# Last MoE of a four-block model: preparing the first two expert tiles inside the attention's last steps, and gating the attention rows ahead of the final sum

**Trace summary.** The page is one execution under the profiler, slowest core; times in us unless marked ns, Lnnn a source line. Parts: engine busy times, 40 slices in busy tenths (PEclk is TensorE's granted clock), DMA queues, the critical chain, the costliest instruction groups (busy, mean ns, idle before and its releaser), DMA issues.

```text
span 1667.5 us, 30393 instructions
## 1 busy us (share of the span) xinstructions
PE 1583.8 (95%) x10956; PEld 1263.5 (76%) x10956; DVE 1096.7 (66%) x2085; ACT 988.2 (59%) x2013; POOL 657.5 (39%) x580
## 2 busy tenths in 40 slices
PE   5699999699999999999998998899999999999998
PEld 3256565378888888888886456788888888889787
DVE  5888886478644446444446577988778778776455
ACT  4488888445433335333334766777877777776543
POOL 3333333133435343333332035676464466644000
PEclk8699999799999999999999999999999999999899
DMA  7556664254343433333330013334444344342220
GB/s 221 178 183 200 197 206 150 86 143 114 99 117 103 116 102 112 105 110 109 108 89 4 9 51 124 117 116 126 132 134 134 121 165 151 130 143 65 58 51 26
DMA packets 111046, 196.22 MB, mean 118 GB/s; under 512 B 16721, under 2 KB 59541, under 8 KB 108073
## 3 DMA queue, kind: packets, MB, share of 16 engines
q1 hardware_dynamic: 110802, 194.27, 38.2%
q10 hardware_dynamic: 96, 0.01, 0.0%
HBM read 167.64 MB, written 25.73 MB: 116 GB/s over the span
## 4 chain that ended last, share of the span: by engine, by line
PE 53%; issue 21%; POOL 12%; DVE 8%; ACT 4%; DMA 1%; POOLq 0%; SPq 0%; DVEq 0%; ACTq 0%
POOL e_hidden L1080 12%; PE bank L68 8%; PE bank L69 8%; PE bank L70 8%; PE bank L283 4%; PE bank L321 4%; PE bank L307 3%; PE bank L2127 3%; PE bank L2095 3%; PE bank L2117 1%; PE bank L1385 1%; PE bank L1384 1%; PE bank L1395 1%; ACT b_turned L2201 1%; DVE b_straight L2290 1%
## 5 line engine op out<-in xcount | busy, mean ns | idle before, releaser
L1080 POOL TENSOR_TENSOR e_hidden<-e_gated,e_comb_wide 128x512 f32<-128x512 f32 x132 | 211.3, 1601 | 343.3 <-DVE e_gated L1045 327.8
L917 ACT CAST e_hidden_hi<-e_hidden 128x512 fp32r<-128x512 f32 x132 | 82.0, 621 | 315.4 <-POOL e_hidden L1080 315.4
L1036 DVE TENSOR_TENSOR e_hidden_lo<-e_hidden,e_hidden_hi 128x512 fp32r<-128x512 f32 x132 | 98.1, 744 | 212.0 <-ACT e_hidden_hi L917 212.0
L70 PE MATMUL bank<-e_x_hi,e_weights_lo 128*128 128x512 f32 x520 | 206.8, 398 | 0.0
L68 PE MATMUL bank<-e_x_hi,e_weights_hi 128*128 128x512 f32 x520 | 205.8, 396 | 0.7 <-ACT e_comb_rows L877 0.7
L69 PE MATMUL bank<-e_x_lo,e_weights_hi 128*128 128x512 f32 x520 | 205.7, 396 | 0.0
L2201 ACT ACTIVATE b_turned<-bank,b_swap_bias 64x512 f32<-64x512 f32 x256 | 174.9, 683 | 32.3 <-PE bank L70 28.0
L528 DVE TENSOR_REDUCE a_negmax<-bank 128x2 f32<-128x512 f32 x256 | 164.8, 683 | 32.2 <-PE bank L283 31.4
L2339 POOL TENSOR_TENSOR b_turned<-b_turned,b_rope_q 128x512 f32<-128x512 f32 x64 | 83.0, 1297 | 182.6 <-ACT b_turned L2201 182.6
L424 ACT ACTIVATE a_exp<-bank 128x512 f32<-128x512 f32 x256 | 143.9, 596 | 18.3 <-PE bank L307 9.5
L68 PE MATMUL bank<-e_weights_hi,e_hidden_hi 128*128 128x256 f32 (+1 forms) x528 | 147.8, 280 | 1.7 <-DVE e_hidden_lo L1036 1.7
(11 more groups left out here) (335 smaller groups left out, 4089.1 us busy)
## 6 DMA issues: line engine op xcount, KB each, us to landing
e_comb_wide<-e_combT SPq DMA_DIRECT2D x130, 256.0 KB, 4.0
e_raw<-in_e_weights SPq DMA_DIRECT2D x64, 384.0 KB, 4.4
b_qk_hi<-b_qk_parts SPq DMA_DIRECT2D x64, 256.0 KB, 2.7
b_qk_lo<-b_qk_parts SPq DMA_DIRECT2D x64, 256.0 KB, 3.0
a_qs<-a_q_parts SPq DMA_DIRECT2D x48, 192.0 KB
a_ks<-a_k_parts SPq DMA_DIRECT2D x48, 192.0 KB
b_qk_parts<-columns SPq DMA_DIRECT2D x32, 256.0 KB, 3.1
b_vw_hi<-b_v_parts SPq DMA_DIRECT2D x16, 512.0 KB, 3.9
```

Source lines behind the costliest of these rows:

```text
L70: return pe.matmul(out, w_lo, x_hi, start=False, stop=stop, skip_group_check=True)
L1036: dve.tensor_tensor(lo[rows, :], m.hidden[at % 2][rows, :], hi[rows, :].bitcast(F32), ALU.subtract).then_inc(s.hidden_lo)
L1080: pool.tensor_tensor(m.hidden[i][rows, :], m.gated[i][rows, :], m.comb_wide[u % E_RING][rows, chunk * BANK:(chunk + 1) * BANK], ALU.mult). ...
```

**Starting point.**

- time, median of 3 runs: 1669.97 us (1667.47 to 1673.83)
- the profiled execution's own time: 1668.78 us
- its span in the trace: 1667.5 us
- mean granted TensorE clock: 0.971
- busy: PE / VectorE / ScalarE / GpSimd: 95% / 66% / 59% / 39%

**Reference program.**

```python
a = _attention(_layernorm(hidden_states, ln1_w, ln1_b), wq, bq, wk, bk, wv, bv, wo, bo)   # 16 heads of 128
h = hidden_states + a
# _moe on x = layernorm(h): T = 2048 tokens, E = 4 experts, I = 256
comb = jnp.zeros((t, E)).at[rows, top_idx].add(softmax(top_vals))      # top 2 of 4
hmid = gelu(einsum('td,edi->tei', x, we1) + be1[None], approximate=False)
eout = einsum('tei,eid->ted', hmid, we2) + be2[None]
out  = einsum('te,ted->td', comb, eout)
...
return h + m
# and around it: x = x + tanh(g_ffn[1]) * (h + m)
```

**Change tried.** The Gelu, weighing, high part and low part of hidden tiles 0 and 1 are issued by ScalarE and VectorE in the attention's steps 66, 67 and 68 instead of after the attention. The MoE's working tiles are laid over attention tiles that are free by then. The bias b2 is loaded at attention step 48, into the rows of the attention's output bias, instead of after the attention; the wait for the attention's rows (`y_added`) before the first down product falls away (its banks are others), and stands before the first of the second chunk. The gated y is added to the residual by VectorE at the MoE steps 4 and 6 of each chunk; at the chunk's end one operation for each half adds the gated down sums to the residual, the first half as soon as its own down products are done. The hunks that only pass new arguments, name semaphores (`half_down`, `gated_y`) and set `Y_GATED_AT = 4, 6` are left out.

```diff
@@ -1680,6 +1680,7 @@
 INPUT_PIECES, GATE_PIECES = 10, 12
 INPUT_AT = (None, 5, RH, 2 * RH)
 LATE_BIAS = 15
+BIAS_LOAD = 3 * RH
 EXPERT_LOAD, EXPERT_LAG, EXPERT_NEXT = 2 * RH + INPUT_PIECES, 2, 7
 
 
...
@@ -1867,6 +1868,9 @@
         if n == RH:
             for dst, src in ((m.gate[:, :, :], io["b_gate"]), (m.b1[:, :, :], io["b_b1"])):
                 sp.dma_start(dst, src).then_inc(s.gate_in, DMA)
+        if n == BIAS_LOAD:
+            sp.wait_ge(s.with_bo, NCHUNK)
+            sp.dma_start(m.bo[0:MOE, :], io["b_b2"]).then_inc(s.b2_in, DMA)
         if n == EXPERT_LOAD:
             sp.wait_ge(s.x_lo, NCHUNK)
             sp.dma_start(m.first_work[:, :, :].rearrange("p e n -> p (e n)"), io["b_w1"]).then_inc(s.experts_in, DMA)
...
@@ -2228,10 +2232,11 @@
                 input_chunk(chunk, piece)
             else:
                 gate_act(k, m, s, chunk, piece, banks[V])
+        first_hidden_act(k, m, moe, s, n)
         last_cells_act(k, cells, before, n)
 
 
-def attention_dve(k, m, w, s, ring, before, cells):
+def attention_dve(k, m, w, s, ring, before, cells, moe):
     dve, banks, own = k.nc.vector, k.banks, k.dve_steps
     by_batch = lambda t: t.rearrange("p (b s) -> p b s", b=CHUNK)
 
...
@@ -2366,17 +2373,19 @@
 
 
 def moe_memory(k, stack):
+
     sb = tensors(k, stack, "moe")
     halves = lambda name, shape: [sb(f"{name}_{half}", shape, F32R) for half in ("hi", "lo")]
-    m = namedtuple("m", "combs b2 hidden hidden_split")
-    return m([sb(f"comb{chunk}", [P, MOE, BANK]) for chunk in range(1, NCHUNK)], sb("b2", [MOE, D]), [sb(f"hidden{i}", [P, BANK]) for i in range(2)], [halves(f"hidden{i}", [P, BANK]) for i in range(3)])
+    m = namedtuple("m", "hidden hidden_split combs")
+    combs = [sb(f"comb{chunk}", [P, MOE, BANK]) for chunk in range(1, NCHUNK - 1)]
+    hidden = [sb(f"hidden{i}", [P, BANK]) for i in range(2)], [halves(f"hidden{i}", [P, BANK]) for i in range(3)]
+    return m(*hidden, combs + [sb(f"comb{NCHUNK - 1}", [P, MOE, BANK])])
 
 
 def moe_sp(k, m, w, s, ring):
     sp, io = k.nc.sync, k.io
 
     sp.wait_ge(s.y_added, 2 * NCHUNK)
-    sp.dma_start(w.b2[:, :], io["b_b2"]).then_inc(s.b2_in, DMA)
     for chunk in range(1, LATE):
         load_moe_comb(k, w.combs[chunk - 1], ring, chunk)
     store_moe_comb(k, m, s, ring, LATE)
...
@@ -2410,7 +2419,6 @@
     def down(n):
         (chunk, e, mb), base = MOE_STEPS[n], 4 + 2 * (MOE_STEPS[n][0] % 2)
         if n == 0:
-            pe.wait_ge(s.y_added, 2 * NCHUNK)
             pe.wait_ge(s.b2_in, DMA)
         pe.wait_ge(s.hidden_lo, n + 1)
         pe.wait_ge(s.w_lo, MOE + e + 1)
...
@@ -2418,12 +2426,16 @@
             pe.wait_ge(s.comb_copied, chunk + 1)
             if chunk >= 2:
                 pe.wait_ge(s.moe_added, 2 * (chunk - 1))
+            elif chunk:
+                pe.wait_ge(s.y_added, 2 * NCHUNK)
         for t in range(CHUNK):
             out, tok = banks[base + t // 2][:, (t % 2) * D:(t % 2 + 1) * D], slice((chunk * CHUNK + t) * P, (chunk * CHUNK + t + 1) * P)
             if e == 0 and mb == 0:
-                pe.matmul(out, m.combT[:, tok], w.b2[:, :], start=t % 2 == 0, stop=False, skip_group_check=True)
+                pe.matmul(out, m.combT[:, tok], m.bo[0:MOE, :], start=t % 2 == 0, stop=False, skip_group_check=True)
             last = product(pe, out, [v[:, t * P:(t + 1) * P] for v in w.hidden_split[n % 3]], [v[:, e, mb, :] for v in m.experts[1]],
                            False, e == MOE - 1 and mb == MB - 1)
+            if e == MOE - 1 and mb == MB - 1 and t == 1:
+                last.then_inc(s.half_down)
         last.then_inc(s.down_sums)
 
     free = (s.y_added, 2 * NCHUNK)
...
@@ -2436,31 +2448,72 @@
             down(n - MOE_LAG)
 
 
+def expert_act(k, m, s, n):
+    (_, e, mb), i, act = MOE_STEPS[n], n % 2, k.nc.scalar
+    act.wait_ge(s.up_sums, n + 1)
+    if n >= 2:
+        act.wait_ge(s.weighted, n - 1)
+    act.activation(m.acts[i][:, :], k.banks[i][:, :], ACT.Gelu, bias=m.b1[:, e, mb:mb + 1]).then_inc(s.acted)
+
+
+def hidden_high(k, w, s, n):
+    act = k.nc.scalar
+    act.wait_ge(s.weighted, n + 1)
+    if n >= 3:
+        act.wait_ge(s.down_sums, n - 2)
+    act.copy(w.hidden_split[n % 3][0][:, :], w.hidden[n % 2][:, :]).then_inc(s.hidden_hi)
+
+
+def hidden_weighted(k, m, w, s, ring, n):
+    (chunk, e, _), i, dve = MOE_STEPS[n], n % 2, k.nc.vector
+    dve.wait_ge(s.acted, n + 1)
+    dve.wait_ge(ring["comb_in"][chunk], MOE * DMA)
+    if n >= 2:
+        dve.wait_ge(s.hidden_lo, n - 1)
+    comb = w.combs[chunk - 1] if chunk else m.first_work
+    dve.tensor_tensor(w.hidden[i][:, :], m.acts[i][:, :], comb[:, e, :], ALU.mult).then_inc(s.weighted)
+
+
+def hidden_low(k, w, s, n):
+    dve, (hi, lo) = k.nc.vector, w.hidden_split[n % 3]
+    dve.wait_ge(s.hidden_hi, n + 1)
+    dve.tensor_tensor(lo[:, :], w.hidden[n % 2][:, :], hi[:, :].bitcast(F32), ALU.subtract).then_inc(s.hidden_lo)
+
+
+def first_hidden_act(k, m, w, s, n):
+
+    at = n - B_STEPS - 2
+    if at == 0:
+        k.nc.scalar.wait_ge(s.gate_in, 2 * DMA)
+        expert_act(k, m, s, 0)
+    if at == 1:
+        expert_act(k, m, s, 1)
+        hidden_high(k, w, s, 0)
+    if at == 2:
+        hidden_high(k, w, s, 1)
+
+
+def first_hidden_dve(k, m, w, s, ring, n):
+    at = n - B_STEPS - 2
+    if at == 0:
+        hidden_weighted(k, m, w, s, ring, 0)
+    if at == 1:
+        hidden_weighted(k, m, w, s, ring, 1)
+        hidden_low(k, w, s, 0)
+    if at == 2:
+        hidden_low(k, w, s, 1)
+
+
 def moe_act(k, m, w, s, ring):
     act, banks = k.nc.scalar, k.banks
 
-    def activate(n):
-        (_, e, mb), i = MOE_STEPS[n], n % 2
-        act.wait_ge(s.up_sums, n + 1)
-        if n >= 2:
-            act.wait_ge(s.weighted, n - 1)
-        act.activation(m.acts[i][:, :], banks[i][:, :], ACT.Gelu, bias=m.b1[:, e, mb:mb + 1]).then_inc(s.acted)
-
-    act.wait_ge(s.gate_in, 2 * DMA)
-    for n in range(EARLY):
-        activate(n)
-    act.wait_ge(s.y_added, 2 * NCHUNK)
     for n in range(len(MOE_STEPS) + MOE_LAG):
         if late_piece(n) is not None:
             gate_act(k, m, s, LATE, late_piece(n), banks[2])
-        if 1 <= n <= len(MOE_STEPS):
-            at = n - 1
-            act.wait_ge(s.weighted, at + 1)
-            if at >= 3:
-                act.wait_ge(s.down_sums, at - 2)
-            act.copy(w.hidden_split[at % 3][0][:, :], w.hidden[at % 2][:, :]).then_inc(s.hidden_hi)
+        if EARLY < n <= len(MOE_STEPS):
+            hidden_high(k, w, s, n - 1)
         if EARLY <= n < len(MOE_STEPS):
-            activate(n)
+            expert_act(k, m, s, n)
 
 
 def moe_dve(k, m, w, s, ring):
...
@@ -2470,30 +2523,25 @@
     for n in range(len(MOE_STEPS) + MOE_LAG):
         if late_piece(n) is not None:
             gate_dve(k, m, s, LATE, late_piece(n), banks[2])
-        if 1 <= n <= len(MOE_STEPS):
-            at = n - 1
-            hi, lo = w.hidden_split[at % 3]
-            dve.wait_ge(s.hidden_hi, at + 1)
-            dve.tensor_tensor(lo[:, :], w.hidden[at % 2][:, :], hi[:, :].bitcast(F32), ALU.subtract).then_inc(s.hidden_lo)
-        if n < len(MOE_STEPS):
-            (chunk, e, _), i = MOE_STEPS[n], n % 2
-            dve.wait_ge(s.acted, n + 1)
-            dve.wait_ge(ring["comb_in"][chunk], MOE * DMA)
-            if n >= 2:
-                dve.wait_ge(s.hidden_lo, n - 1)
-            comb = w.combs[chunk - 1] if chunk else m.first_work
-            dve.tensor_tensor(w.hidden[i][:, :], m.acts[i][:, :], comb[:, e, :], ALU.mult).then_inc(s.weighted)
+        if EARLY < n <= len(MOE_STEPS):
+            hidden_low(k, w, s, n - 1)
+        if EARLY <= n < len(MOE_STEPS):
+            hidden_weighted(k, m, w, s, ring, n)
         if n >= MOE_LAG and (n - MOE_LAG + 1) % (MOE * MB) == 0:
             chunk = (n - MOE_LAG) // (MOE * MB)
             base = 4 + 2 * (chunk % 2)
-            dve.wait_ge(s.down_sums, n - MOE_LAG + 1)
-            pair = lambda half: m.y[chunk][:, 2 * half:2 * half + 2, :]
-            out = lambda half: k.resid[:, chunk * CHUNK + 2 * half:chunk * CHUNK + 2 * half + 2, :]
             for half in range(2):
-                dve.tensor_tensor(pair(half), pair(half), banks[base + half][:, :].rearrange("p (b n) -> p b n", b=2), ALU.add).then_inc(k.dve_steps.tick())
-            for half in range(2):
-                dve.wait_ge(k.dve_steps.sem, k.dve_steps.n - 1 + half)
-                dve.scalar_tensor_tensor(out(half), pair(half), k.gates[:, 3:4], out(half), ALU.mult, ALU.add).then_inc(s.moe_added)
+                rows = k.resid[:, chunk * CHUNK + 2 * half:chunk * CHUNK + 2 * half + 2, :]
+                dve.wait_ge(s.gated_y, 2 * chunk + half + 1)
+                if half:
+                    dve.wait_ge(s.down_sums, n - MOE_LAG + 1)
+                else:
+                    dve.wait_ge(s.half_down, chunk + 1)
```

(29 more changed lines are left out.)

**Outcome.** The edit hardly moved the run time (-0.41%).

The changed kernel takes 1662.46 us (median of 13 runs, 1658.75 to 1668.37) against 1670.0 us before (13 runs beside them, 1665.11 to 1673.83). The ratio is 0.9959, 95% interval 0.9946 to 0.9972: faster by 7.5 us between the medians, clear of noise. The profiled execution took 1663.41 us, with a span of 1662.1 us and a mean granted TensorE clock of 0.972.

What follows compares the result with a forecast made beforehand. TensorE was taken to bound the kernel from 1190 us on. Gap 3.4, clock 4.9 and tail 1.9 us sum to 10.2 us, less about 1 us for falls without a gap: likeliest 1660.5 us, range 1656 to 1666 us.

Steps and rivals of the forecast that it cites:

- clock term: First down step and the up product behind it: full instead of half clock gives back 3.7 + 1.2 = 4.9 us.
- The favoured outcome: Whole kernel: faster by over 0.5%, chance 0.55; likeliest time 1660.5 us.
- the gap: TensorE's idle 3.40 us before the first down product: early Gelu, split and b2 load close it, -3.4 us.
- the tail: After the last matmul: four VectorE additions shrink to one operation of 0.7 us, -1.9 us.
- The deduction of 1 us: About 1 us taken off the summed gain, because a clock fall may come without a gap.
- the fall at 1615 us: Kernel before, at 1615 us: the clock fell with TensorE busy, so a fall may come without a gap.
- The counter-case: First down steps at clock 0.50 regardless, another chunk-boundary fall, last projections some 2 us late: 1672 us; slower had chance 0.03.

**Why the prediction was right in its time, and too high in its clock term.**

The time was forecast as 1660.5 us (1656 to 1666), and 1662.46 us was measured. The favoured outcome, a gain over 0.5% (chance 0.55), did not come: the gain is 0.41%, within 0.5% (chance 0.42). The forecast's own terms, 3.4 us for the gap, 4.9 us for the clock and 1.9 us for the tail, less 1 us, give 9.2 us and so 1660.8 us; it wrote 1660.5 us.

The main cause of the gain: TensorE's idle gap of 3.40 us ahead of the first down product of the MoE is closed, and with it the stretch of 12.6 us at clock 0.51 behind it gives way to one of 10.1 us at 0.83. With a gap of 4.39 us put back into the changed kernel, all else kept, it took 1670.38 us, ratio 1.0002 (0.9988 to 1.0016) to the kernel before: as slow as before. That gap is 1 us longer than the old one, and the shorter chunk end stayed in.

The first down product is the first matmul that reads the prepared expert tiles; each of the MoE's four chunks of tokens starts with such a step, in which four bias matmuls run among the products. The account from TensorE's end of the last early up product to the end of the span, from the timelines (us; the first column is the idle time, the second runs from the first down product to the end of the last matmul):

| kernel | idle | matmul stretch | after it | together | timed median |
|---|---|---|---|---|---|
| before | 3.4 | 111.1 | 5.0 | 119.5 | 1670.0 |
| changed | 0 | 109.1 | 3.1 | 112.2 | 1662.46 |
| new chunk end alone | 3.4 | 112.0 | 3.1 | 118.5 | 1669.02 |
| early expert work alone | 0 | 108.8 | 5.0 | 113.8 | 1664.19 |
| changed, with a gap of 4.4 us | 4.4 | 111.7 | 3.1 | 119.2 | 1670.38 |
| changed, without the bias matmuls | 0 | 94.6 | 3.1 | 97.7 | 1647.35 |

The change gives 3.4 + 2.0 + 1.9 = 7.3 us, against 7.5 us between the medians. The two profiled spans differ by 5.4 us only (1667.5 and 1662.1 us), because in the changed kernel's profiled execution the work ahead of the account ended 1.9 us later, a shift that is there before the attention's first output product and so does not come from the change.

- **The gap** was forecast to close for 3.4 us. It did: the first down product starts at 1549.86, when the last up product ends. The early work fitted ScalarE's idle time; its table load took 1.28 us, Gelu 0 followed at once, and the attention's next operation still waited 1.01 us for TensorE. The attention took as long as before, 492.7 against 492.8 us from its first output product to its last. The Trainium skill, "ScalarE: Activation LUTs", on what a table load costs, gives about 1283 ns for the load and a drain of about 1380 ns beside it. This trace agrees on the load (1.28 us); Gelu 0 starts 1.30 us after the load does, so no drain behind it is seen here.
- **The tail** was forecast as 1.9 us: the old end has four VectorE operations after the last matmul, the new one has one. The span ends 3.1 us after the last matmul instead of 5.0 us. With the new chunk end alone the kernel took 1669.02 us, ratio 0.9995 (0.998 to 1.001), which allows 1.9 us, allows nothing as well, and rules out that it carries the gain.
- **The clock** was the term that was mis-sized. The step said that a full clock after the gap gives back 4.9 us, less 1 us for falls without a gap: 3.9 us. The time lost to the clock in the MoE fell by only 2.7 us, from 9.6 to 6.9 us, and the matmul stretch by 2.0 us, with 0.3 us of new waiting in it. At the first chunk start the loss fell by 4.5 us (6.2 to 1.7), near the forecast. But the second and fourth chunk starts, at clock 1.00 before, now lost 1.8 and 1.7 us, and the third still 1.7 us after 3.4 us. The deduction of 1 us was right in kind and, by these two traces, too small. The medians leave about as much, 7.5 less 3.4 and 1.9, or 2.2 us. Over all the timed runs the size is less sure. An execution's span times one minus its mean clock is 45.5 us on average over 13 runs of the changed kernel and 49.2 us over 21 of the kernel before, 3.7 us less with an interval of about 1.4 to 6 us (an estimate from each run's span and clock, which also counts some 0.7 us of lowered clock inside the old gap): the clock did give time back, and 2.7 and 3.9 us both lie inside.
- **What lowers the clock** was only half seen. The prediction named the idle gap, and treated the fall at 1615 us as one that came from nowhere. The falls stand at the chunk starts, where four bias matmuls with 4 rows, each recorded as a pair, run among the products. Without these matmuls, sixteen in all, the clock was 1.00 from 1560 to 1642 us (the last matmul ends at 1642.3 us), and the kernel took 1647.35 us; the one fall left stood behind 2.3 us of new idle time. The span times one minus the clock was 40.3 us on average in its 4 runs, against 45.5 us with the bias matmuls. So a fall can follow either idle time or such a group here, but need not: in the kernel before the second and the fourth group had none. Idle time alone can bring one: in the kernel before the clock fell about 2 us into the gap, with no bias matmul run yet. A gap just ahead of a group gave the longest falls, 12 to 13 us at half clock in the kernel before and with the gap put back, and about 10 us with the new chunk end alone (13.3 us at clock 0.62). Whether it is the 4 rows or the plain f32 tiles of the bias matmuls (the products use fp32r) was not tried; plain f32 matmuls with 128 rows run in the attention while the clock is 1.00. The Trainium skill, "TensorE: Matmul & The Clock Gate", in the part on the clock gate, says that "the default state is throttled, and activity releases the throttle"; the falls behind idle time agree. At the chunk starts of the changed kernel the clock fell with TensorE listed as busy throughout (9.70 of 9.70 us at clock 0.82 at the fourth).

The counter-case, in which the clock halves in the first down steps regardless and the moved work delays the last projections by 2 us, came in part: the clock did fall in the first down step, though for under 4 us, and at the other chunk starts, but the last projections were not delayed, and the kernel was not slower.

What stays open: which groups have a fall. The clock fell at chunk starts 1, 3 before; 1, 2, 3, 4 changed; 1, 3, 4 with either part alone; 1, 3 with the gap put back. Each is one profiled execution, so whether the pattern belongs to the kernel or to the execution is not shown. Executions of one kernel do differ: the mean clock of the changed kernel's 13 runs goes from 0.970 (span 1667.0 us) to 0.976 (1657.4 us), that is from 50 to 40 us of span times one minus the clock, wherever in the kernel that lies.

**What to carry to other kernels.**

A gap on the engine that bounds the kernel can cost more than its length: here 3.4 us of it came with 4.5 us more lost to the lowered clock right behind it. Closing it won less than that, since other places lost clock instead: 2.7 us over the whole MoE in the two traces. But before counting all of the lowered clock as won, look at the granted clock at every other place with the same mix of matmuls; where it falls there with no gap, it may fall here too, and it may fall in places that ran clean. An operation chain after the last matmul can be priced by its own rows: 1.9 us here, of which the timed runs say only that they allow it. And one profile is one execution: look at the mean clock of every timed run before a difference of a few us in the clock is put down to the kernel.

**What the hardware did that was not expected.**

The bias matmuls cost more than they look. Each has only 4 rows and is recorded as two instructions; from its start to the next product matmul's it takes 0.62 us at full clock (1585.40 to 1586.02 us, kernel before), against about 0.12 us from start to start for a product matmul with 128 rows and as many columns. Leaving out all sixteen, four at each chunk start, took the changed kernel from 1662.46 to 1647.35 us: 15.1 us with the clock that falls behind them, twice the gain of this change. The number of rows is perhaps not what costs: they are plain f32, where the products are fp32r, and in the attention four plain f32 matmuls with 128 rows and half as many columns take 1.05 us.

A VectorE operation on 128x16 values took 2.18 us in the changed kernel, while GpSimd ran a 2.58 us operation beside it (the first two rows); in the kernel before, where the same 128x16 operation took 0.17 us, a 128x512 subtraction of usually 0.69 us took 2.54 us beside the same GpSimd operation (the last two rows).

```profile
1570.92 2.18 DVE L2003 TENSOR_TENSOR b_padded<-b_padded,b_gate_peak 128x16 f32<-128x16 f32 x1
```

```profile
1570.49 2.58 POOL L2038 TENSOR_TENSOR b_x_lo<-b_second_columns,b_x_hi 128x1024 fp32r<-128x1024 f32 x1 [32.32 <-ACT b_x_hi L1968]
```

```profile
1576.32 2.54 DVE L2477 TENSOR_TENSOR moe_hidden_lo<-moe_hidden,moe_hidden_hi 128x512 fp32r<-128x512 f32 x1 [0.47 <-ACT moe_hidden_hi L2461]
```

```profile
1575.91 2.40 POOL L2034 TENSOR_TENSOR b_x_lo<-b_second_columns,b_x_hi 128x1024 fp32r<-128x1024 f32 x1 [39.65 <-ACT b_x_hi L1964]
```

In the changed kernel both ended together, at about 1573.1 us; in the kernel before VectorE's ended 0.5 us after GpSimd's. TensorE's only wait in the changed kernel's MoE, 0.3 us for VectorE ahead of the second chunk's bias matmuls, stands some 7 us behind it; that the one led to the other was not tried.
